# Twelve expert tiles in a phase instead of fourteen, and all sums of routed and shared rows behind the last tile

### Which function is being tuned?

```python
xn = _layernorm(x, axis=-1)                      # x: (8, 512, 256)
# attention
qkv = (xn @ W_qkv + b_qkv).reshape(B, T, 3, H, Dh)
attn = jnp.einsum('bhtd,bhsd->bhts', q, k) * scale
attn = jnp.where(fenwick_mask(T)[None, None], attn, -jnp.inf)
s = (softmax(attn) @ v) @ W_proj + b_proj
# experts
sh = gelu(xf @ sw1 + sb1) @ sw2 + sb2
logits = xf @ gate_w.T + expert_bias
topv, topi = jax.lax.top_k(logits, 2)
w = softmax(topv)                                # combine: w at the chosen experts
h = gelu(jnp.einsum('td,edh->eth', xf, rw1) + rb1[:, None, :])
out_e = jnp.einsum('eth,ehd->etd', h, rw2) + rb2[:, None, :]
routed = jnp.einsum('te,etd->td', combine, out_e)
f = sh + routed
out = x + s * silu(f)
```

### What does the change do?

Twelve tiles start in each of phases 2 to 6 and ten in phase 7, where before phases 2 to 6 had fourteen each and phase 7 none. The steps of the last tiles that trail behind go with phase 7 instead of phase 6. The three sums that were woven into phase 7 move to phase 8, whose only attention work is the weighted values of batch 7; six sums stand in phase 8 and two behind it, as before. No instruction is added or removed.

```diff
-TILES_AT = {2: 14, 3: 14, 4: 14, 5: 14, 6: 14}
+TILES_AT = {2: 12, 3: 12, 4: 12, 5: 12, 6: 12, 7: 10}
 INPUTS_AT = {3: 2, 4: 2, 5: 2, 6: 2}
 SCATTERS_AT = {0: 22, 1: 42}
-ENDS_AT = {7: 3, 8: 6}
+ENDS_AT = {8: 6}
...
         n = TILES_AT.get(b, 0) * 5
-        if b == B - 2:
+        if b == B - 1:
             n = len(tiles)
         mine, tiles = tiles[:n], tiles[n:]
```

### Where does the old version spend its time?

One profiled execution on the slowest core, in us unless ns is written; L12 is line 12 of the kernel. 1 busy time (PEld: TensorE's weight loads), 2 busy tenths in 40 slices (PEclk: granted clock), 3 DMA queues, 4 the chain that ended last, 5 costly groups with the idle time before them and its releaser, 6 DMA issues.

```text
span 552.0 us, 7309 instructions
## 1 busy us (share of the span) xinstructions
PE 465.7 (84%) x2200; PEld 370.5 (67%) x2200; DVE 364.2 (66%) x463; ACT 224.3 (41%) x470; POOL 288.4 (52%) x228
## 2 busy tenths in 40 slices
PE   0899998979919898999999999999999756378585
PEld 0799866657618786888888888877888623244252
DVE  5800696169997975894697559646955867754541
ACT  2663153234222454645554654545454602032121
POOL 4400017777780386576757756755675553235530
PEclk9999999999969999999999999999999969579888
DMA  8999246997698588869959995999499698967962
GB/s 273 390 404 315 76 132 204 276 265 229 192 267 258 174 230 257 250 195 277 251 166 260 293 231 166 252 259 238 146 262 256 151 294 226 258 172 245 306 210 76
DMA packets 67727, 129.52 MB, mean 235 GB/s; under 512 B 8743, under 2 KB 42536, under 8 KB 67691
## 3 DMA queue, kind: packets, MB, share of 16 engines
q1 hardware_dynamic: 61259, 112.21, 71.4%
q0 software_dynamic: 6432, 16.85, 9.7%
HBM read 35.83 MB, written 35.26 MB: 129 GB/s over the span
## 4 chain that ended last, share of the span: by engine, by line
PE 52%; DMA 18%; DVE 11%; SPq 8%; issue 5%; ACT 5%; POOL 1%; DVEq 0%; POOLq 0%; ACTq 0%
PE bank_d L893 25%; DMA w_e<-shared 5%; DMA xs<-slots 5%; PE q_ps L914 5%; PE bank_d L891 4%; PE q_ps L893 4%; DMA routed<-ys,xs 3%; SPq L458 3%; DVE sco L811 3%; DMA vslots<-v 3%; PE bank_d L905 3%; SPq L460 2%; PE bank_d L949 2%; PE bank_d L990 2%; PE bank_d L1007 2%
## 5 line engine op out<-in xcount | busy, mean ns | idle before, releaser
L893 PE MATMUL bank_d<-w_e,tile_f 128*128 (+1 forms) x688 | 175.8, 380 | 0.0
L576 POOL TENSOR_TENSOR acc<-acc,vslots 128x1024 f32<-128x1024 f32 x49 | 116.8, 2383 | 68.7 <-DVE vslots L861 67.6
L893 PEld LDWEIGHTS bank_d<-w_e,tile_f 128*128 128x128 f32 x688 | 118.3, 190 | 10.0
L861 DVE TENSOR_TENSOR vslots<-vslots,prb_ps 128x1024 f32<-128x1024 f32 x56 | 68.0, 1215 | 85.4 <-DMA vslots<-v 85.4
L554 POOL DMA_INDIRECT slots<-rows,where x64 | 66.2, 1035 | 77.7 <-issue 76.2
L580 POOL DMA_INDIRECT routed<-ys,xs x70 | 69.7, 996 | 53.7 <-ACT ys L659 40.1
L806 DVE TENSOR_TENSOR kslot<-q_ps,kslot 128x1024 f32<-128x1024 f32 x56 | 68.0, 1214 | 22.3 <-DMA kslot<-k 22.3
L811 DVE TENSOR_REDUCE sco<-kslot 128x64 f32<-128x1024 f32 x56 | 67.0, 1208 | 0.0
L893 PE MATMUL bank_d<-wqkv,xnt 128*128 128x256 f32 x256 | 66.1, 388 | 0.0
L891 PE MATMUL bank_d<-brow,tile_row 128*128 128x256 f32 x140 | 52.7, 377 | 1.4 <-ACT tile_f L641 0.7
L999 PE MATMUL bank_d<-w_e,cst 128*128 128x512 f32 x32 | 21.9, 772 | 34.8 <-DMA w_e<-shared 34.8
(11 more groups left out here) (125 smaller groups left out, 752.2 us busy)
## 6 DMA issues: line engine op xcount, KB each, us to landing
kslot<-k SPq DMA_DIRECT2D x24, 448.0 KB
vslots<-v SPq DMA_DIRECT2D x24, 448.0 KB
xs<-slots SPq DMA_DIRECT2D x70, 129.0 KB, 5.3
slots<-vslots SPq DMA_DIRECT2D x1, 8772.0 KB, 30.0
rows<-in_x SPq DMA_DIRECT2D x16, 512.0 KB, 7.0
w_e<-routed SPq DMA_DIRECT2D x8, 1024.0 KB, 7.4
kslot<-k SPq DMA_DIRECT2D x16, 256.0 KB
vslots<-v SPq DMA_DIRECT2D x16, 256.0 KB
```

Of the source, the lines that this page charges most:

```text
L576: pool.tensor_tensor(dst, dst, src[:], ALU.add).then_inc(pv_added, 1)
L861: dve.tensor_tensor(dst.rearrange("p (h n) -> p h n", n=DH), src.rearrange("p (h n) -> p h n", n=DH), p, ALU.mult).then_inc(pv_done, 1)
L893: mm = pe.matmul(o, left(c), right(c), start=False, stop=c == CH - 1)
```

### How fast was the old version?

| | before |
|---|---|
| time, median of 3 (lowest to highest) | 558.08 us (549.71 to 559.61) |
| profiled execution: time, span | 553.83 us, 552.0 us |
| TensorE (PE) busy | 465.7 us, 84% of the span |
| VectorE (DVE) busy | 364.2 us, 66% |
| GpSimd (POOL) busy | 288.4 us, 52% |
| ScalarE (ACT) busy | 224.3 us, 41% |
| moved by DMA | 129.52 MB, 235 GB/s on average |

### Did it help?

Slower: a run takes 3.7% more time than it did.

| | before | after |
|---|---|---|
| time, median (lowest to highest) | 553.89 us (549.43 to 559.61, 4 runs) | 569.85 us (566.23 to 573.35, 4 runs) |
| profiled execution: time, span | 553.83 us, 552.0 us | 570.64 us, 568.8 us |
| TensorE (PE) busy | 465.7 us | 470.0 us |
| first matmul of batch 7's queries | 427.44 us | 416.92 us |
| first load of a sum | 441.06 us | 472.18 us |

The kernel became slower: ratio 1.0368, 95% interval 1.0255 to 1.0481.

A forecast was written before the change was run, and what follows sets the result against it. The prediction took TensorE to limit the middle phases, with transfers next at 46 to 48 us. Last rows at 456 us, plus 16, 70 and 6, gave 548 us; likeliest 549 us, range 533 to 565.

The forecast's parts named there:

- the lost cover: Sums: before, three ran inside phase 7; now all eight start after the last rows, with little else left beside them.
- Twelve instead of fourteen tiles give 4 us a phase, 20 us up to batch 7's queries.: Phases 2 to 6: each loses 5 us of TensorE, 4 credited; batch 7's queries come near 411 instead of 431 us.
- transfers as the next limit: Phases 2 to 6: transfers for shifted keys and values become the next limit at 46 to 48 us a phase.
- Phase 7 with ten tiles lets the last rows land 45 us behind batch 7's queries.: Phase 7: 38 us of VectorE work beside ten tiles (25 us of TensorE); last rows land near 456 instead of 441 us.
- The first sum's step comes 16 us behind the first load.: Start of the tail: 16 us from the last rows' landing to the first sum's VectorE step; 15.9 us before.
- The other seven come 10 us apart.: Tail: with little else left, the later sums' steps take 10 us each, 70 us in all.
- the old pace of 10.9 us: Tail before the change: spacing of the six VectorE steps from the third sum (491.6 us) to the eighth (546.1 us).
- the forecast span of 548 us: Whole kernel: 456 us for the last rows, plus 16, 70, and 6 for the last step and store.
- The route to the other side: Transfers hold phases at 50 us, sums take 12 us each at TensorE clock 0.75 to 0.90; ends near 575 us.
- Its balance: Whole kernel: forecast gain before batch 7's queries set against lost cover of the sums; only about 4 of 20 us remain.

### Why was the prediction wrong?

**The main cause of the slowdown is that no sum runs beside the attention of phase 7 any more.** With the three sums moved from phase 7 to phase 8 and the tiles left where they were, the kernel took 567.96 us against 551.61 us (ratio 1.023, interval 1.010 to 1.037), and the whole change took 569.85 us. The 2 us between the two are less than the runs of either differ among themselves (562.7 to 568.6 and 566.2 to 573.4 us), so spreading the tiles on top of that neither gained nor lost anything that can be told. In the traces the two halves of the spreading cancel: with it batch 7's queries came 13.5 us earlier (416.9 instead of 430.4 us, both without sums in phase 7), but from there to the first load of a sum it took 55.3 instead of 38.9 us.

The trace shows how. Before, the first load of a sum went out at 441.1 us, while phase 7 was under way. With the sums moved alone it went out at 469.2 us although the last tile's scatter had gone out at 441.8 us; the tail from there to the end shrank only from 110.9 to 97.6 us. A start 28.2 us later and a tail 13.4 us shorter make the 14.8 us that the span grew. The three sums did cost phase 7 something while they were in it. The last step of batch 7's softmax on VectorE, before and with the sums moved alone:

```profile
491.34 0.28 DVE L836 TENSOR_TENSOR prb_far<-ex,red 128x128 f32<-128x128 f32 x1
```

```profile
474.69 2.43 DVE L836 TENSOR_TENSOR prb_far<-ex,red 128x128 f32<-128x128 f32 x1
```

Counted from the first matmul of batch 7's queries (427.4 and 430.4 us) that is 63.9 against 44.3 us to its start, or 64.2 against 46.8 us to its end: three sums made phase 7 some 17 to 20 us longer. Standing alone, three sums take about 32 us of the tail, an estimate from the 10.7 us that one took there after the whole change (488.2 to 562.9 us, seven steps). The difference is 12 to 15 us. That of the two spans is 14.8 us, of which 2.9 us had arisen before batch 7's queries, where both kernels do the same work. Why a sum costs less beside attention was not tested; it fits the tail after the change, where no engine has work throughout (TensorE 61.7, VectorE 27.5, GpSimd 19.3 and ScalarE 13.4 of 96.6 us).

The prediction counted the lost cover too; it failed in the sizes of three of its terms. Point by point, what it said and what came:

- *Twelve instead of fourteen tiles give 4 us a phase, 20 us up to batch 7's queries.* It gave 10.5 us. This is the step that failed most: the term was mis-sized by half. The reason it named, transfers as the next limit, was right, but the phases stopped at 49.6 us and not at the 46 to 48 us that it took. It let a phase shrink until its 46 us of transfers filled it. The DMA share did not rise, though; it stayed at 0.88. Over four phases matmuls fell by 9% (1138 to 1031), but bytes only by 5% (233 GB/s in 206.89 us are 48.2 MB, 231 GB/s in 198.36 us are 45.8 MB) and the time by 4%, 2.1 us a phase. With most bytes of the shifts left out, phases of twelve tiles took 46.2 us on average, and TensorE was busy throughout; that is one run, but far outside what two executions of the same work differ by. Such a difference is some 3 us: batch 7's queries came at 427.4 and 430.4 us in two traces with fourteen tiles, at 416.9 and 419.7 us in two with twelve, and the four phases took 206.9 and 205.7 against 198.4 and 202.1 us. So the gain of 10.5 us is known to some 3 us, and that of a phase is 1 to 2 us.
- *Phase 7 with ten tiles lets the last rows land 45 us behind batch 7's queries.* Counted from the same point (the last projection of these queries, 3.4 us behind the first matmul) it was 51.8 us. Too short by 7 us: the prediction took the phase as the sum of VectorE's work and a little waiting, and left out GpSimd's list. With the shifts cut short, the stretch from the first matmul still took 50.2 instead of 55.3 us, so their bytes explain 5 us at most. GpSimd's timeline below shows the last scatters queued behind the phase's last addition: it ended at 466.8 us, and three scatters and their landing took until 472.1 us, 5.4 us more. No run moved them, so this is read from the trace and not tested.
- *The first sum's step comes 16 us behind the first load.* It came 16.0 us behind (472.18 to 488.19 us).
- *The other seven come 10 us apart.* They came 10.7 us apart on average, 5 us more in all. The prediction took the old pace of 10.9 us to be partly contention that would go away. It is a ring: a buffer is loaded, added on TensorE, put through silu, multiplied, stored, and only then loaded again, for two buffers at once, at 20 us or more a round. With the next load put ahead of the multiplication and the store, a round took 16.4 us and the tail 82.7 instead of 96.6 us.

The three misses are 9.4, 6.8 and 4.6 us (the last with the 0.1 us by which the end came sooner behind the eighth sum), and they are the 20.8 us between the forecast span of 548 us and the measured 568.8 us. The route to the other side that it named was phases held at 50 us by transfers and sums 12 us apart, for 575 us. Its first half came (49.6 us), its second did not (10.7 us), and phase 7, which it left as it was, took 7 us more instead; that 575 us lies near the 569.85 us measured is in part luck. Its balance was a small difference of large terms: -20, +35 and -19 us, of which the first rested on phases whose transfers the rows already showed at 0.86 to 0.90 busy; the measured terms are -10.5, +41.6 and -14.3 us.

GpSimd's timeline at the end of phase 7, after the change (start, length, and in brackets the idle time ahead of it and what ended it), and ahead of it the step of ScalarE that made the third last tile's rows:

```profile
454.53 0.47 ACT L659 ACTIVATE ys<-bank_d,xs 128x256 f32<-128x256 f32 x1 [0.60 <-PE bank_d L893]
```

```profile
460.43 2.35 POOL L576 TENSOR_TENSOR acc<-acc,vslots 128x1024 f32<-128x1024 f32 x1 [3.08 <-DVE vslots L861]
462.94 1.44 POOL L580 DMA_INDIRECT routed<-ys,xs  x1 [0.16 <-POOL acc L576]
464.40 2.36 POOL L576 TENSOR_TENSOR acc<-acc,vslots 128x1024 f32<-128x1024 f32 x1
466.93 1.53 POOL L580 DMA_INDIRECT routed<-ys,xs  x1 [0.17 <-POOL acc L576]
468.76 0.98 POOL L580 DMA_INDIRECT routed<-ys,xs  x1 [0.30 <-issue]
470.04 0.98 POOL L580 DMA_INDIRECT routed<-ys,xs  x1 [0.30 <-issue]
```

The last three tiles' rows go out one behind the other after the phase's last addition; the addition ahead of that one had waited 3.08 us for VectorE's product. The first of these three tiles had its rows ready at 455.0 us, and its scatter went out at 466.93 us, directly behind the addition that began at 464.40 us. The Trainium skill, in "PSUM — Partial Sum Buffer", section "Engine vs sequencer instructions", says that GpSimd's queue is strictly first in, first out. This trace agrees.

How a late transfer reaches TensorE inside a phase stands in the chain of waits of after (start, length, what):

```profile
301.93 5.82 issue
307.80 2.38 POOL acc L576
310.33 10.70 DMA routed<-ys,xs
321.04 6.67 DMA xs<-slots
327.76 0.44 PE bank_d L990 x2
```

and in the list of waits in the four phases of after (who waited for whom, us, times, longest):

```profile
DVE vslots L861 <- DMA vslots<-v: 50.6, 15, 7.3
POOL acc L576 <- DVE vslots L861: 33.0, 12, 6.8
...
PEld bank_d L990 <- DMA xs<-slots: 13.2, 9, 3.1
```

VectorE waits for shifted values, GpSimd's next addition waits for VectorE, the tile's scatter stands behind that addition, and a later tile's load waits until the scatter has landed, as it goes into the same buffer. In the chain above, the 5.82 us called issue are such a wait: GpSimd's own row at 307.80 us has it idle for 5.87 us until VectorE's product came, and VectorE's row for that product, at 306.49 us, has 6.39 us of waiting for shifted values. So TensorE pays for a late shift of the attention, though its tile needs nothing from it. That these waits go back to the bytes of the shifts agrees with the run that left most of them out, where TensorE was busy for 184.6 of 184.9 us.

### What carries over to other kernels?

Before work is spread thinner to relieve one engine, read the DMA share of the very phases that shall shrink: at 0.88 busy they shrank by 1 to 2 us, about as their bytes did, and not by the two tiles' 5 us of TensorE. Ask first what the moved work was covering: three sums that cost 17 to 20 us beside attention take about 32 us by themselves. And in a ring of two buffers, put the next load ahead of whatever doesn't need the buffer any more; here that swap alone took the tail from 97 to 83 us and the changed kernel from 569.85 to 559.09 us. What it would do for the kernel before was not run.

### Seen of the hardware

In the tail TensorE's clock fell and rose again from round to round. Windows of after: the idle time before a round's first sum, the first half of that sum, and what followed.

```profile
518.40:522.98 4.58, 0.00 (x1) 0.03 (x1) 2.45 (x2) 0.60 (x1) 0.00 (x0) 0.83 0.91 313
522.98:528.20 5.22, 5.22 (x6) 2.15 (x7) 0.00 (x0) 0.00 (x0) 0.00 (x0) 0.50 0.99 324
528.20:532.00 3.80, 3.80 (x14) 2.23 (x13) 0.29 (x1) 1.19 (x2) 0.00 (x0) 0.99 0.20 70
```

After 4.6 us without work, the first half of the sum ran at a granted clock of 0.50, the lower of the two levels (1.2 of 2.4 GHz), and took 5.2 us; the work behind it ran at 0.99. The Trainium skill, "TensorE: Matmul & The Clock Gate", section "What's actually happening", says that TensorE's clock has these two states and that activity brings it to the higher one. The trace agrees, with 0.50 and 0.99 in adjoining windows. The first pair of matmuls of a sum took 2.05 us in this round and in the next (542.8 us), against 1.02 us for such a pair at the higher level (515.6 us). As this lies inside the ring, it should lengthen a round by the time lost there; no run tested that.
